# Compressed-interaction network on one core: layer 1 of the first chunk in plain fp32, W1 split from SBUF

### What does this kernel compute?

```python
# x: (2048, 32, 32) = (B, F, D); W0 (128, 32*32), W1 (128, 64*32), W2 (1, 64*32); all fp32
h = x
for i, (W, b) in enumerate(zip(Ws, bs)):
    O, H = W.shape[0], h.shape[1]
    z = relu(einsum('bhd,bmd,ohm->bod', h, x, W.reshape(O, H, F)) + b[None, :, None])
    if i < 2:
        h, direct = z[:, :O // 2], z[:, O // 2:]
    else:
        direct = z
    directs.append(direct)
return sum(concatenate(directs, axis=1), axis=-1)      # (2048, 129)
```

### What was edited?

Four things. Chunk 0 of layer 1 is one fp32 matmul a tile, with unsplit weights w1T32 and unsplit products: no casts and no low parts for it. W1 leaves PSUM by one ScalarE copy a group into w1T32, which lies in the fourth buffer of xlo; one ScalarE cast and one VectorE subtraction over all 16 tiles then make w1Th and w1Tl from SBUF, and chunk 3's load of that buffer waits until chunk 0 and the split are through with it. The hb of chunk 1 is made by four ScalarE copies from direct, as that of chunk 0, and not by DMA. And the layer 0 of chunks 1 and 2 moves in the queues (on TensorE into and behind chunk 0's units).

```diff
# SyncE
-                if c == 0:
-                    spread_hb(1, 1)
...
+                if c == 0:
+                    sp.wait_ge(s_used["S"], 1)
+                    sp.wait_ge(s_wl, 2)
+                    load_lo(BUFS - 1, BUFS - 1)
                 if c + BUFS < NC:
                     sp.wait_ge(s_p1["S"], c + 1)
                     load_lo(c + BUFS, k)
...
-            load_lo(3, 3)
             chunks(step)
# GpSimd
+                if c == 0:
+                    return
                 low("P", c)
...
# TensorE
+            def unit32(n, first=False, last=False):
+                if n in "ABCD":
+                    pe.wait_ge(s_dp, "ABCD".index(n) + 1)
+                else:
+                    pe.wait_ge(s_p1[n], 1)
+                for t in range(FIRST[n], FIRST[n] + COUNT[n]):
+                    moving = v[:, t - FIRST["A"], :] if n in "ABCD" else prod1[:, t, :]
+                    mm = nc.tensor.matmul(z1[0][:, :], w1T32[:, t, :], moving,
+                                          start=first and t == FIRST[n], stop=last and t == FIRST[n] + COUNT[n] - 1)
+                mm.then_inc(s_used[n], 1)
...
+                if c == 0:
+                    unit32("A", first=True)
+                    unit32("P")
+                    layer0(1, 1, 0)
+                    unit32("Q")
+                    unit32("B")
+                    unit32("R")
+                    unit32("C")
+                    unit32("D")
+                    unit32("S", last=True)
+                    layer0(2, 2, 0)
+                    return
...
-            layer0(1, 1, 0)
             pe.wait_ge(s_trc, 2 + GROUPS)
-            pe.wait_ge(s_wl, GROUPS + 1)
# ScalarE
+                else:
+                    for q in range(4):
+                        row = H + Q * ((q + 1) % 2)
+                        last = nc.scalar.copy(h1[1][Q * q:Q * q + Q, :], direct[row:row + Q, c, :])
+                    last.then_inc(s_hb, 1)
...
+                if c == 0:
+                    out0(1, 1)
+                    copy_ha(1, 1)
+                    copy_x(2)
+                    copy_hb(1)
+                    return
...
-                nc.scalar.copy(w1Th[:, 4 * g:4 * g + 4, :], z1_tiles(g, 0, 4)).then_inc(s_trc, 1)
+                nc.scalar.copy(w1T32[:, 4 * g:4 * g + 4, :], z1_tiles(g, 0, 4)).then_inc(s_trc, 1)
+            act.wait_ge(s_trc, 2 + GROUPS)
+            nc.scalar.copy(w1Th[:, :, :], w1T32).then_inc(s_wh, 1)
# VectorE
+                if c < 2:
+                    layer0(c + 1, c + 1, 0)
                 if c == 0:
-                    layer0(1, 1, 0)
+                    mult("Q", c, k)
+                    mult_dp("B", c, k)
+                    dve.wait_ge(s_hb, 1)
+                    mult("R", c, k)
+                    mult_dp("C", c, k)
+                    mult_dp("D", c, k)
+                    mult("S", c, k)
+                    return
...
-            for g in range(GROUPS):
-                if g == 2:
-                    layer0(0, 0, 0)
-                dve.wait_ge(s_trc, g + 3)
-                nc.vector.tensor_tensor(w1Tl[:, 4 * g:4 * g + 4, :], z1_tiles(g, 0, 4),
-                                        w1Th[:, 4 * g:4 * g + 4, :].bitcast(F32), ALU.subtract).then_inc(s_wl, 1)
+            layer0(0, 0, 0)
+            dve.wait_ge(s_wh, 1)
+            nc.vector.tensor_tensor(w1Tl[:, :, :], w1T32, w1Th[:, :, :].bitcast(F32), ALU.subtract).then_inc(s_wl, 1)
```

More of the change, by code:

```diff
@@ L90, in cin_kernel @@
         outT = prod1flat[:, 0:CB * (O + 1)].rearrange("p (j o) -> p j o", o=O + 1)
+        w1T32 = xlo[:, BUFS - 1, :, :].rearrange("p t n -> p (t n)").rearrange("p (t o) -> p t o", o=O)
         w0T = sb("w0T", [P, T0, O])
@@ L123, in cin_kernel @@
         s_wl = sem("weights_low")
+        s_wh = sem("weights_high")
         s_top = sem("first_slab_rows_written")
@@ L334, in low @@
             def low(n, c):
-                pool.wait_ge(s_hi[n], c + 1)
+                pool.wait_ge(s_hi[n], c)
                 nc.gpsimd.tensor_tensor(prodl[:, tiles(n), :], prod1[:, tiles(n), :],
@@ L347, in step @@
                 if pairs:
-                    pool.wait_ge(s_lo["Q"], c + 1)
+                    pool.wait_ge(s_lo["Q"], c)
                     low16(i + 1)
@@ L382, in _ @@
                 pe.wait_ge(s_trc, g + 1)
-                if g >= 1:
-                    pe.wait_ge(s_wl, g)
+                if g == 1:
+                    pe.wait_ge(s_wl, 1)
                 for j in range(4):
@@ L401, in layer0 @@
                 nc.tensor.matmul(z0[:, :], w16l[:, k, :], prod16r[:, :], start=False, stop=True).then_inc(s_z0, 1)
+            def unit32(n, first=False, last=False):
[8 more added lines that the diff above has]
+                mm.then_inc(s_used[n], 1)
             def unit(n, c, k, first=False, last=False):
-                pe.wait_ge(s_lo[n], c + 1)
+                pe.wait_ge(s_lo[n], c)
                 z = z1[k % 2][:, :]
@@ L433, in step @@
                 later = i >= 1
+                if c == 0:
[10 more added lines that the diff above has]
+                    return
                 if c >= 2:
                     pe.wait_ge(s_z1r, c - 1)
+                if c == 1:
+                    pe.wait_ge(s_wl, 2)
                 unit("A", c, k, first=True)
@@ L444, in step @@
                 unit("P", c, k)
-                if 1 <= c < NC - 2:
+                if c + 2 < NC:
                     layer0(c + 2, (k + 2) % BUFS, i + (k + 2) // BUFS)
@@ L449, in step @@
                 unit("S", c, k, last=True)
-                if c == 0:
-                    layer0(2, 2, 0)
             layer0(0, 0, 0)
-            layer0(1, 1, 0)
             pe.wait_ge(s_trc, 2 + GROUPS)
-            pe.wait_ge(s_wl, GROUPS + 1)
             chunks(step)
@@ L477, in cast @@
                 act.wait_ge(s_p1[n], c + 1)
-                if c >= 1:
-                    act.wait_ge(s_used[n], c)
+                act.wait_ge(s_used[n], c)
                 nc.scalar.copy(prodh[:, tiles(n), :], prod1[:, tiles(n), :]).then_inc(s_hi[n], 1)
@@ L502, in copy_hb @@
             def copy_hb(c):
-                act.wait_ge(s_hbs, 48 * c)
                 if c >= 1:
                     act.wait_ge(s_p1["S"], c)
-                nc.scalar.copy(h1[1][:, :], hbs[:, :]).then_inc(s_hb, 1)
+                if c >= 2:
+                    act.wait_ge(s_hbs, 48 * (c - 1))
+                    nc.scalar.copy(h1[1][:, :], hbs[:, :]).then_inc(s_hb, 1)
+                else:
[3 more added lines that the diff above has]
+                    last.then_inc(s_hb, 1)
             def round16(g):
@@ L534, in step @@
                 cast_dp("B", c)
-                if 1 <= c < NC - 1:
+                if 2 <= c < NC - 1:
                     out0(c + 1, (k + 1) % BUFS)
@@ L541, in step @@
                 cast("R", c)
-                if c == 0:
-                    out0(1, 1)
+                if c == 1:
+                    out0(2, 2)
                 if k == 2 and (i + 1 < NS):
@@ L546, in step @@
                 cast_dp("D", c)
-                if c >= 1:
-                    out1(c - 1, (k - 1) % BUFS, i + (k - 1) // BUFS)
+                out1(c - 1, (k - 1) % BUFS, i + (k - 1) // BUFS)
                 if c + 1 < NC:
@@ L553, in step @@
                     copy_hb(c + 1)
-                if c == 0:
-                    copy_x(2)
             for half in range(2):
@@ L583, in _ @@
             copy_ha(0, 0)
[L584 to L587, removed]
+            copy_hb(0)
             copy_x(1)
@@ L631, in mult @@
             def mult(n, c, k):
-                if c >= 1:
-                    dve.wait_ge(s_lo[n], c)
+                if c == 1:
+                    dve.wait_ge(s_used[n], 1)
+                elif c >= 2:
+                    dve.wait_ge(s_lo[n], c - 1)
                 nc.vector.tensor_tensor(prod1[:, tiles(n), :],
@@ L638, in mult_dp @@
             def mult_dp(n, c, k):
[L639 to L643, removed]
+                if c == 0:
+                    product = v[:, FIRST[n] - FIRST["A"], :]
+                else:
+                    product = dp[:, :]
+                    if n != "A":
+                        dve.wait_ge(s_lo["ABCD"["ABCD".index(n) - 1]], c)
+                    elif c >= 2:
+                        dve.wait_ge(s_lo["D"], c - 1)
+                nc.vector.tensor_tensor(product, h1[SIDE[n]][:, :], xlo[:, k, TILE0[n], :],
                                         ALU.mult).then_inc(s_dp, 1)
             def low_dp(n, c):
-                dve.wait_ge(s_dh, 4 * c + "ABCD".index(n) + 1)
+                dve.wait_ge(s_dh, 4 * c - 3 + "ABCD".index(n))
                 nc.vector.tensor_tensor(prodl[:, FIRST[n], :], dp[:, :], prodh[:, FIRST[n], :].bitcast(F32),
```

### What does the profiler show before the change?

One profiled execution on the slowest core, in us unless ns is written; L12 is line 12 of the kernel. 1 busy time (PEld: TensorE's weight loads), 2 busy tenths in 40 slices (PEclk: granted clock), 3 DMA queues, 4 the chain that ended last, 5 costly groups with the idle time before them and its releaser, 6 DMA issues.

```text
span 1999.4 us, 24811 instructions
## 1 busy us (share of the span) xinstructions
PE 1958.2 (98%) x7656; PEld 1408.6 (70%) x7656; DVE 1900.0 (95%) x1855; ACT 1578.1 (79%) x1973; POOL 1863.6 (93%) x588
## 2 busy tenths in 40 slices
PE   5899999999999999999999999999999999999997
PEld 3677777777777777777777777777777777777775
DVE  5999999999999999999999999999999999999996
ACT  4787888887888788788778888777877887887784
POOL 3799999999999999999999999999999999999996
PEclk9999999999999999999999999999999999999999
DMA  8998888899888889888888988898888898889861
GB/s 205 204 203 195 198 195 194 186 202 203 193 190 196 196 197 202 193 186 198 200 191 196 199 194 188 200 200 194 194 197 189 196 201 199 188 192 201 190 157 34
DMA packets 286005, 381.63 MB, mean 191 GB/s; under 512 B 107504, under 2 KB 107504, under 8 KB 285616
## 3 DMA queue, kind: packets, MB, share of 16 engines
q1 hardware_dynamic: 284960, 378.45, 84.9%
q10 hardware_dynamic: 912, 1.59, 0.3%
HBM read 345.53 MB, written 17.84 MB: 182 GB/s over the span
## 4 chain that ended last, share of the span: by engine, by line
PE 96%; DVE 1%; DMA 1%; SPq 1%; POOL 1%; ACT 1%; issue 0%; ACTq 0%; DVEq 0%
PE z L410 69%; PE z L398 22%; PE uz L421 2%; PE z L401 1%; PE z L400 1%; POOL prodl L336 1%; PE uz L427 0%; DMA x_chunks<-in_r_x_dram 0%; DVE prod L634 0%; DMA h<-in_L_rec_W_dram 0%; DMA hbs<-direct 0%; DVE prod L601 0%; SPq L212 0%; DVE prod L628 0%; ACT hb L586 0%
## 5 line engine op out<-in xcount | busy, mean ns | idle before, releaser
L336 POOL TENSOR_TENSOR prodl<-prod,prodh 128x2048 fp32r<-128x2048 f32 (+1 forms) x512 | 1782.6, 3519 | 95.5 <-ACT prodh L480 92.9
L480 ACT CAST prodh<-prod 128x2048 fp32r<-128x2048 f32 (+1 forms) x512 | 756.6, 1478 | 145.5 <-PE z L410 88.4
L410 PE MATMUL z<-prodh,w1Th 128*128 128x512 f32 x2048 | 803.5, 392 | 6.4 <-DVE prodl L648 5.7
L410 PE MATMUL z<-prodh,w1Tl 128*128 128x512 f32 x2048 | 797.6, 389 | 0.0
L410 PE MATMUL z<-prodl,w1Th 128*128 128x512 f32 x2048 | 797.5, 389 | 0.0
L398 PE MATMUL z<-prod,w0T 128*128 128x512 f32 x1024 | 464.8, 597 | 11.6 <-DVE prod L628 11.6
L410 PEld LDWEIGHTS z<-prodh,w1Th 128*128 128x128 f32 x2048 | 384.7, 188 | 119.0 <-issue 31.0
L410 PEld LDWEIGHTS z<-prodh,w1Tl 128*128 128x128 f32 x2048 | 384.8, 188 | 81.5
L410 PEld LDWEIGHTS z<-prodl,w1Th 128*128 128x128 f32 x2048 | 385.0, 188 | 79.4
L648 DVE TENSOR_TENSOR prodl<-dp,prodh 128x512 fp32r<-128x512 f32 x512 | 350.8, 685 | 49.7 <-ACT prodh L486 42.1
L486 ACT CAST prodh<-dp 128x512 fp32r<-128x512 f32 x512 | 300.1, 586 | 114.4 <-DVE dp L643 111.2
(11 more groups left out here) (59 smaller groups left out, 740.0 us busy)
## 6 DMA issues: line engine op xcount, KB each, us to landing
xlo<-x_chunks SPq DMA_DIRECT2D x512, 256.0 KB, 6.9
xhi<-x_chunks SPq DMA_DIRECT2D x512, 256.0 KB, 4.6
x<-x_chunks SPq DMA_DIRECT2D x512, 64.0 KB, 5.4
hbs<-direct SPq DMA_DIRECT2D x254, 64.0 KB, 2.0
hbs<-direct SPq DMA_DIRECT2D x127, 128.0 KB, 2.4
x_chunks<-in_r_x_dram SPq DMA_DIRECT2D x132, 64.0 KB, 2.3
xa<-x_chunks SPq DMA_DIRECT2D x64, 128.0 KB, 5.2
xb<-x_chunks SPq DMA_DIRECT2D x64, 128.0 KB, 4.9
```

Source lines behind the costliest of these rows:

```text
L336: nc.gpsimd.tensor_tensor(prodl[:, tiles(n), :], prod1[:, tiles(n), :], prodh[:, tiles(n), :].bitcast(F32), ALU.subtract).then_inc(s_lo[n], 1)
L410: mm = nc.tensor.matmul(z, w, p, start=first and t == FIRST[n] and m == 0, stop=last and t == FIRST[n] + COUNT[n] - 1 and m == len(passes) ...
L480: nc.scalar.copy(prodh[:, tiles(n), :], prod1[:, tiles(n), :]).then_inc(s_hi[n], 1)
```

### What were the times without the change?

| | |
|---|---|
| median of 3 runs | 2002.07 us (2002.03 to 2002.6) |
| the profiled execution | 2001.25 us, its span 1999.4 us |
| busy: PE, DVE, ACT, POOL | 98%, 95%, 79%, 93% |
| chain that ended last | PE 96% |
| mean granted TensorE clock | 0.996 of full |
| DMA | 381.63 MB, mean 191 GB/s |

### What happened to the run time?

The kernel needs nearly the same time, 0.21% less.

The changed kernel takes 1997.93 us (median of 12 runs, 1997.08 to 2000.09) against 2002.22 us for the kernel before on the same chip (2000.84 to 2003.46): a ratio of 0.9979, 95% interval 0.9971 to 0.9988. That is faster by 4.3 us, where 11 us were forecast and 1987 us to 1997 us was the range. The profiled execution took 1998.25 us, its span is 1996.2 us; before the span was 1999.4 us.

A forecast was written before the change was run, and what follows sets the result against it. TensorE was taken to bound the kernel, waiting for others only before 65.2 us. Of 18.8 us lost there to waits and slow clock, less 2.8 for fp32 and 5 for remaining waits, 11.0 us come off: 1991 us, range 1987 to 1997.

The forecast's parts named there:

- nothing is repaid behind the start: After 65 us: what TensorE gains by then comes off the end whole, because the later chunks keep their work.
- Its sum: TensorE from 27 to 65.2 us: 18.8 us lost, less 2.8 for fp32, less 5 for waits that stay, gives 11.0 us.
- behind 110 us nothing is repaid: Late part of the kernel: TensorE, busy for all of 44.80 us from 65.2 to 110 us, stays so to the end.
- the 5 us left for waits that stay: Start: first products of chunks 0 and 1, GpSimd's first low part of chunk 1, slow clock after them; 5 us.
- what held the start before: Before 65.2 us: chunk 0's low parts come from GpSimd, and hb of chunk 1 by a DMA taking 4.18 us.
- the price of fp32: Chunk 0 of layer 1: an fp32 tile costs 0.86 us against 0.68, so 16 tiles cost 2.8 us more.
- the way in which it might end slower: Chunk 3's held load meets a full DMA; chunks 2 and 3 wait some 15 us: about 2006 us; slower by over 0.2%: 0.05.
- The outcome held likeliest: Whole kernel: faster by over 0.2%, chance 0.87, against 0.08 for within 0.2% and 0.05 for slower by over 0.2%.

### Why was the prediction right in its direction and wrong in its size?

**The main cause of the measured outcome.** The change takes 11.1 us out of the start, counted where TensorE begins unit C of chunk 1, and gives some 7 of them back to late transfers. The unsplit W1 lies in the buffer that chunk 3's x data are to fill, so that load (1 MB) is held until chunk 0 is through and leaves at 53.3 us instead of 44.1. The DMA is 0.46 to 0.76 busy from 40 to 52 us and has no room after (1.04 to 1.09 from 52 to 68 us); chunk 3's data and the hb transfer of chunk 2, which is queued behind them, land late. With the unsplit W1 laid elsewhere and chunk 3's load issued at 37 us the kernel took 1993.32 us (ratio to the kernel before 0.9952, interval 0.994 to 0.9965) instead of 1997.93 (0.9979, interval 0.9971 to 0.9988); with the hb transfer of chunk 2 also issued ahead of chunk 4's load, 1992.42 us (0.995).

**Wrong: that nothing is repaid behind the start.** The prediction let what TensorE gains by 65 us come off the end whole, because the later chunks keep their work. Its sum (18.8 us lost to waits and the slow clock, less 2.8 for fp32, less 5 for waits that stay) ends where TensorE begins unit C of chunk 1. The timeline of TensorE in the kernel before shows the start of layer 0 of chunk 1, of that unit, and of layer 0 of chunks 3 and 4; that of the kernel after shows the start of chunk 0, of the same unit, and of layer 0 of chunk 4 (its layer 0 of chunk 3 begins at 64.64 us):

```profile
34.31 5.38 PE L398 MATMUL z<-prod,w0T 128*128 128x512 f32 x8 [7.49 <-DVE prod L628]
...
65.17 0.80 PE L410 MATMUL z<-prodh,w1Th 128*128 128x512 f32 x1 [3.60 <-DVE prodl L648]
...
72.30 3.59 PE L398 MATMUL z<-prod,w0T 128*128 128x512 f32 x8
...
87.08 3.59 PE L398 MATMUL z<-prod,w0T 128*128 128x512 f32 x8
```

```profile
28.84 1.80 PE L417 MATMUL z<-v,xlo 128*128 128x512 f32 x2 [2.80 <-DVE v L683]
...
54.04 0.50 PE L428 MATMUL z<-prodh,w1Th 128*128 128x512 f32 x1 [0.71 <-DVE prodl L688]
...
84.03 3.59 PE L405 MATMUL z<-prod,w0T 128*128 128x512 f32 x8
```

Up to unit C of chunk 1 the sum came out: 54.04 us instead of 65.17, 11.1 us where 11.0 were forecast. Then the lead shrinks, to 7.7 us at layer 0 of chunk 3 and to 3.1 at layer 0 of chunk 4. The first loss, 3.5 us, is a wait of 2.11 us for GpSimd's first low part, one of 2.46 us for the x data of chunk 3, and some 0.6 in short gaps, less 1.7 that the kernel before loses there to a slow clock (24 passes in 7.29 us, which take 5.61 at full clock). The second, 4.6 us, is the wait of 2.64 us ahead of unit C of chunk 2, whose hb comes late, and 24 slow passes behind it (7.34 us); the kernel before had paid for its slow passes earlier. The two waits for transfers and the slow passes make 6.8 us, for which the sum had nothing: this is the step that failed. With both cures, chunk 3's load not held and the hb transfer ahead of chunk 4's load, the lead is 11.3 us at unit C of chunk 1 (53.88 us) and still 10.6 us at layer 0 of chunk 4 (76.53 us).

**Right: behind 110 us nothing is repaid.** TensorE is busy for 890.00 of 890 us from 110 to 1000 us in both kernels. The first matmul of layer 2 is a mark behind the start: from it to the end of the span it is 1885.2 us before (114.24 to 1999.4), after (110.96 to 1996.2) and in the run with both cures (104.02 to 1989.2). The changed kernel is 3.3 us ahead at that mark, and the cured one 10.2.

**Nearly right, and partly by luck: the 5 us left for waits that stay.** The term named the first products of chunks 0 and 1, GpSimd's first low part of chunk 1 and the slow clock. Up to unit C of chunk 1 the waits measured 2.80 + 0.31 + 0.71 us and the slow clock 1.6 us (unit A's two passes 1.80 us and unit P's eight 4.46, where the same numbers took 1.02 and 3.60 later in chunk 0): 5.5 us. Layer 0 of chunk 0 was through 0.8 us sooner (ScalarE reads it at 26.07 us instead of 26.85), which the sum had not counted and which covers the excess. GpSimd's first low part, 2.11 us, comes behind that unit; with it the term measures 7.6 us instead of 5.

**Half shown: what held the start before.** Chunk 0's low parts from GpSimd and the 4.18 us transfer of hb of chunk 1 were said to hold the start. With both gone, the product for layer 0 of chunk 2 begins at 44.08 us instead of 52.83, and GpSimd reaches chunk 1 at 50.84 us instead of 59.92. But TensorE in the kernel before waits for GpSimd not once from 26 to 66 us. Its 14.7 us of waits are all for VectorE, 7.49 of them for the product of layer 0 of chunk 1, which stands in its queue ahead of all of chunk 0. In the changed kernel two units of chunk 0 stand ahead of that layer 0, and chunk 0 begins at 28.84 us instead of 39.99. No run separates this new order from the low parts that are left out. With the hb transfer put back alone the kernel took 2000.56 us (0.999, interval 0.9981 to 0.9999, which overlaps that of the change), but its trace shows no wait of TensorE for that transfer: chunk 0 ended 2.7 us later because its early passes ran at a lower granted clock, before the transfer was issued. What the transfer cost stays open.

**Right: the price of fp32.** 16 tiles at 0.86 us were set against 0.68 us of three fp32r passes. The trace after has four fp32 tiles in 3.60 us at full clock, the end of the last included.

**Wrong: the chance of the way in which it might end slower.** Held load, hb queued behind it, no room on the DMA: that was told as a tail worth 15 us that would turn the gain into a loss. It did happen, at less than half the price (the 6.8 us above), and so the gain shrank instead of turning. It was treated as a case that comes whole or not at all, and that was wrong too. A load that moves into a full stretch is paid for in part: with chunk 4's load issued behind the hb transfer of chunk 2 instead of ahead of it, hb was copied 4.2 us sooner (64.11 us instead of 68.28), and the kernel took 1995.18 us. The outcome held likeliest, faster by over 0.2%, came with 0.21% (interval 0.12 to 0.29%): that it came on this side of the line was luck.

The Trainium skill, page DMA: Bandwidth & Descriptors, section Queues, rings and completion order, says that each DMA engine takes the descriptors of one ring in order. The traces agree: the hb transfer of chunk 2, on the same queue as the loads of xlo, took 7.59 us to land behind two of them, and came 4.2 us sooner when 1 MB of them was put behind it (SyncE then issued it 2.9 us sooner too).

**Not settled.** With the held load issued ahead of the xhi load instead of behind it, the kernel took 2000.54 us (0.9991, interval 0.9983 to 1.0), slower than the change by over 2 us in the median, though the intervals meet and its profiled execution, 1998.15 us, was level with it. The slower of its runs show a lower mean granted clock (0.994 at 2003.0 us, 0.996 at 1998.15 us); what lowered it was not traced. That the load's hold then stops everything behind it in SyncE's order is seen in a trace with the same order of these two loads (DMA share 0.27 from 48 to 52 us).

### What carries over to other kernels?

A lead at the start is followed from mark to mark, as what is gained early can be given back before the steady part begins. A buffer lent for a start-up trick is paid for by the load that it holds: before lending, look whether the DMA has room in the stretch to which that load moves, and lend a buffer whose next load is far away (here v, h2, direct and hbs instead of xlo). When a start is made shorter, the transfers behind it must fit into the shorter time; read the DMA's share in windows of a few microseconds for gaps and for full stretches, and fill the gaps first. A small transfer on the critical path is issued ahead of the large loads that nobody waits for yet.

### What did the runs show of the hardware that was not expected?

The same early work took different times in different executions, by the clock TensorE was granted. Layer 0 of chunk 0, eight passes, took 3.67 us in the changed kernel and 6.69 us in a kernel that differs from it only in the order of loads issued later (chunk 3's ahead of the xhi load, chunk 4's behind the hb transfer of chunk 2); unit P of chunk 0 took 4.46 and 5.80 us. Timeline of TensorE and busy time by window, kernel after:

```profile
20.62 3.67 PE L405 MATMUL z<-prod,w0T 128*128 128x512 f32 x8 [1.36 <-DVE prod L662]
```

```profile
32.00:36.00 4.00, 4.00 (x10) 1.82 (x9) 4.00 (x4) 0.00 (x0) 0.00 (x0) 0.93 1.08 229
```

and the kernel with both loads moved:

```profile
21.11 6.69 PE L408 MATMUL z<-prod,w0T 128*128 128x512 f32 x8 [1.85 <-DVE prod L665]
```

```profile
32.00:36.00 4.00, 3.94 (x6) 1.27 (x5) 3.80 (x3) 1.17 (x2) 0.00 (x0) 0.50 0.71 181
```

In the second TensorE ran at 1.2 GHz (0.50) for a whole stretch in which the first was granted 0.93 of 2.4 GHz. Chunk 0 ended some 3.5 us later for it, while the medians of the kernels differ by 1 to 5 us: with a start bound in this way, one trace of each kernel is too little to rank them.
